# GpSimd copies gather indices ahead of a wait, and scatter indices between two gathers, in a mixture-of-experts kernel

### What does this kernel compute?

```python
x = x + _L0_xattn_ref(_layernorm(x), ctx_1024, ctx_1024, wq, bq, wk, bk, wv, bv)   # 16 heads
x = x + _L0_ffn_ref(_layernorm(x), Wg, bg, W1, b1, W2, b2)

# inside _L0_ffn_ref
gate_scores = softmax(x @ Wg + bg)
topk_scores, topk_idx = top_k(gate_scores, 2)          # then divided by their sum
for e in range(8):
    h = gelu(x @ W1[e] + b1[e])                        # 256 -> 1024
    output += (h @ W2[e] + b2[e]) * combine_w[..., e:e + 1]
```

### What was edited?

The copy of the gather's indices (`get_idx`) moves from behind the wait for `xt_sb` to ahead of it, behind a wait for the previous item's gathers (`gat`). The copy of the scatter's indices (`put_idx`), with its two waits for the previous scatters, moves from behind both gathers to between them. The same instructions are issued otherwise.

```diff
-            def put_rows(k):
+            def copy_put_idx(k):
 
                 for half in range(2):
                     wait_alone(pool, put_s[half], (k - 2) * 16)
                 pool.tensor_copy(put_idx[:], ids_put[:, bass.ds(pool.snap(col_of_put), 2)]).then_inc(put_q, 1)
+                pool.reg_mov(col_of_put, col_of_next)
+
+            def put_rows(k):
+
                 wait_alone(pool, put_q, k - 2)
                 wait_alone(pool, y1_s, k)
                 add_rows(1)
                 wait_alone(pool, y_s, k)
                 add_rows(0)
-                pool.reg_mov(col_of_put, col_of_next)
-
-            def next_rows(k, col):
-                wait_alone(pool, xt_sb, k)
+
+            def item(column):
+
+                k = pool.snap(g)
+                col = pool.snap(column)
+                wait_alone(pool, gat, (k - 1) * 32)
                 pool.tensor_copy(get_idx[:], ids_get[:, bass.ds(col, 2)]).then_inc(idx_s, 1)
                 wait_alone(pool, idx_s, k - 2)
-                get_rows(get_idx)
-
-            def item(column):
-
-                k = pool.snap(g)
-                col = pool.snap(column)
-                next_rows(k, col)
+                wait_alone(pool, xt_sb, k)
+                get_half(0, get_idx)
+                copy_put_idx(k)
+                pool.reg_mov(col_of_next, col)
+                get_half(1, get_idx)
                 put_rows(k)
-                pool.reg_mov(col_of_next, col)
                 pool.reg_add(g, g, 1)
...
             wait_alone(pool, xt_sb, k)
             get_rows(get_idx)
+            copy_put_idx(k)
             put_rows(k)
+            copy_put_idx(k + 1)
             put_rows(k + 1)
             wait_alone(pool, gat, k * 32)
```

More of the change, by code:

```diff
@@ L1581, in put_rows @@
                 add_rows(0)
-                pool.reg_mov(col_of_put, col_of_next)
-            def next_rows(k, col):
-                wait_alone(pool, xt_sb, k)
-                pool.tensor_copy(get_idx[:], ids_get[:, bass.ds(col, 2)]).then_inc(idx_s, 1)
-                wait_alone(pool, idx_s, k - 2)
-                get_rows(get_idx)
             def item(column):
@@ L1593, in item @@
                 col = pool.snap(column)
-                next_rows(k, col)
+                wait_alone(pool, gat, (k - 1) * 32)
+                pool.tensor_copy(get_idx[:], ids_get[:, bass.ds(col, 2)]).then_inc(idx_s, 1)
+                wait_alone(pool, idx_s, k - 2)
+                wait_alone(pool, xt_sb, k)
[3 more added lines that the diff above has]
+                get_half(1, get_idx)
                 put_rows(k)
-                pool.reg_mov(col_of_next, col)
                 pool.reg_add(g, g, 1)
```

### What did one profiled run look like?

The page is one execution under the profiler, slowest core; times in us unless marked ns, Lnnn a source line. Parts: engine busy times, 40 slices in busy tenths (PEclk is TensorE's granted clock), DMA queues, the critical chain, the costliest instruction groups (busy, mean ns, idle before and its releaser), DMA issues.

```text
span 419.2 us, 12707 instructions
## 1 busy us (share of the span) xinstructions
PE 386.1 (92%) x4268; PEld 354.1 (84%) x4269; DVE 294.2 (70%) x830; ACT 238.1 (57%) x520; POOL 168.4 (40%) x198
## 2 busy tenths in 40 slices
PE   3899999989999976999989999999999999999991
PEld 3778888878887865879879999899999989999991
DVE  6468877786788787487746659595959569678660
ACT  3386765555665643447545548474748538566550
POOL 4153211111111112206646556565455555546732
PEclk9999999989999999799999999999999999999996
DMA  7981111111111012137553434545282812222122
GB/s 205 374 305 52 41 39 41 53 40 40 38 62 29 27 28 65 39 103 216 151 166 57 135 49 125 156 125 158 61 228 32 262 22 43 44 42 51 41 40 25
DMA packets 33031, 39.91 MB, mean 95 GB/s; under 512 B 6684, under 2 KB 29160, under 8 KB 32872
## 3 DMA queue, kind: packets, MB, share of 16 engines
q1 hardware_dynamic: 23904, 29.04, 21.3%
q0 software_dynamic: 8448, 10.16, 13.4%
q10 hardware_dynamic: 648, 0.31, 0.3%
HBM read 31.03 MB, written 10.03 MB: 98 GB/s over the span
## 4 chain that ended last, share of the span: by engine, by line
PE 50%; issue 16%; DVE 14%; DMA 9%; POOL 5%; ACT 2%; POOLq 2%; ACTq 0%; DVEq 0%
DMA out<-yw,put_idx 9%; PE ps L675 5%; PE ps L678 5%; PE ps L679 5%; PE ps L648 5%; PE ps L649 4%; PE ps L653 4%; DVE negmax L998 4%; PE ps L700 2%; PE ps L459 2%; PE ps L492 2%; PE ps L465 2%; PE ps L483 2%; DVE hT_hi L1410 2%; PE ps L498 2%
## 5 line engine op out<-in xcount | busy, mean ns | idle before, releaser
L906 ACT ACTIVATE h_chunk<-ps,bias_now 128x256 f32<-128x256 f32 x160 | 72.8, 473 | 90.5 <-PE ps L653 60.5
L1535 POOL DMA_INDIRECT out<-yw,put_idx x44 | 75.1, 1707 | 31.4 <-issue 23.2
L675 PE MATMUL ps<-w_hi,hT_lo 128*128 128x256 f32 x280 | 81.7, 292 | 1.9 <-DVE hT_lo L1412 0.8
L678 PE MATMUL ps<-w_lo,hT_hi 128*128 128x256 f32 x280 | 78.2, 279 | 0.0
L679 PE MATMUL ps<-w_hi,hT_hi 128*128 128x256 f32 x280 | 78.1, 279 | 0.0
L648 PE MATMUL ps<-xT_hi,w_hi 128*128 128x256 f32 x240 | 62.1, 282 | 0.0
L649 PE MATMUL ps<-xT_hi,w_lo 128*128 128x256 f32 x240 | 61.4, 279 | 0.0
L675 PEld LDWEIGHTS ps<-w_hi,hT_lo 128*128 128x128 f32 x280 | 52.5, 188 | 5.7 <-DVE hT_lo L1412 5.5
L1412 DVE TENSOR_TENSOR hT_lo<-h_chunk,hT_hi 128x512 fp32r<-128x512 f32 x80 | 55.4, 693 | 2.8
L825 ACT ACTIVATE pT<-ps 128x512 f32<-128x512 f32 x64 | 33.0, 603 | 35.8 <-PE ps L498 35.8
L678 PEld LDWEIGHTS ps<-w_lo,hT_hi 128*128 128x128 f32 x280 | 52.7, 188 | 0.0
(11 more groups left out here) (194 smaller groups left out, 722.6 us busy)
## 6 DMA issues: line engine op xcount, KB each, us to landing
w_raw<-in_L_ffn_W SPq DMA_DIRECT2D x18, 1024.0 KB, 5.8
ctxT<-in_ctx SPq DMA_DIRECT2D x16, 128.0 KB, 2.2
out<-x SPq DMA_DIRECT2D x16, 128.0 KB, 1.7
token_table<-xn SPq DMA_DIRECT2D x16, 128.0 KB, 1.7
x_all<-in_x SPq DMA_DIRECT2D x1, 1536.0 KB, 9.7
b_bc<-in_L_ffn_b SPq DMA_DIRECT2D x1, 1024.0 KB, 14.8
out<-yw,put_idx POOLq DMA_INDIRECT x44, 3.9
rows<-token_table,get_idx POOLq DMA_INDIRECT x40, 3.0
```

The lines of the kernel that those rows point to most:

```text
L675: m = pe.matmul(y, h_lo_f, w2_hi[par][:, f, :], start=(f == 0), stop=False)
L678: pe.matmul(y, h_hi_f, w2_lo[par][:, f, :], start=False, stop=False)
L906: act.activation(h_chunk[:, f % 4, :], ps[:, HB[f % 4], 0:ITEM], ACT.Gelu_apprx_tanh, bias=bias_now[par][:, f:f + 1]).then_inc(h_act, 1)
L1535: pool.indirect_dma_start(out_rows, bass.IndirectOffsetOnAxis(put_idx[:, half:half + 1], 0), yw[half][:], None, bounds_check=N - 1, oob_is ...
```

### How long did it take before?

| What | Before |
|---|---|
| Time, median of 3 runs | 421.12 us (416.96 to 421.71) |
| The profiled execution's own time | 420.91 us |
| Span of the profiled execution | 419.2 us |
| TensorE matmul busy | 386.1 us (92%) |
| VectorE busy | 294.2 us (70%) |
| ScalarE busy | 238.1 us (57%) |
| GpSimd busy | 168.4 us (40%) |
| Scatter issues on GpSimd | 44, 1707 ns each |
| Gather issues on GpSimd | 40, 1066 ns each |
| Issue to landing, median | scatter 3.9 us, gather 3.0 us |

### What did the forecast say?

The prediction took TensorE to bound the kernel where the change acts. A gain of 4 us, less 2 us for the second gather's new wait, left about 2 us: 419.0 us, between 414.5 and 423.0.

### Did it help?

The kernel now needs 1.5% more time.

The changed kernel takes 424.15 us (median of 4 runs, 423.94 to 429.16), the kernel before 419.88 us (416.96 to 421.71): a ratio of 1.0147, with a 95% interval of 1.0075 to 1.0218. It is slower by some 1.5%, 4.3 us by the medians; the interval lies above 1 and reaches just past 2%.

The account below looks back on a forecast made before the run.

Parts of the forecast that it names:

- TensorE bounds the item stage, and its idle 4.94 us are about all that a shorter GpSimd path can give back: TensorE between 190 and 405 us: busy 37.05 of 40 us, then 173.01 of 175 us, so 4.94 us idle caps the gain.
- About 1.7 us less on GpSimd's path for each item: GpSimd, each item: about 0.18 + 0.84 us less before the gather and 0.73 us less before the scatter, mostly slack.
- the 1.02 us that it counted ahead of the gather: GpSimd, before each item's gather: about 0.18 + 0.84 us falls away with the index copy done ahead of the wait.
- the share that it counted as gain (4 us before deductions): VectorE's scatter waits, 21.4 us, shorten by 15 us in all; TensorE's idle 4.94 us, partly other waits, limits the gain to 4.
- The moved wait takes 1 to 2 us off the gain: Second gather, now behind the previous item's scatters: late landings delay rows for TensorE's transposes, 1 to 2 us off the gain.
- The strongest way to the other side: Second gather late by 1.5 us in six items, transposes waiting for all: 9 us on, 2 off, 428 us; no separate chance given.
- The chance of staying within 2%: Whole kernel: 0.85 for a time within 2% of before, against 0.10 for faster and 0.05 for slower by over 2%.

### Why was the prediction wrong?

The main cause of the slowdown: the copy of the scatter's indices brought its wait with it, the wait for the landing of the previous item's scatters (the stores that add its results to the output). It now stands ahead of the second of the two gathers that load an item's rows (an item is 256 tokens of one expert), and TensorE needs that gather's rows next: its transposes waited 11.8 us for rows where it had been 2.5 us. The wait alone, added to the kernel before with nothing moved, took it from 419.69 to 432.23 us (ratio 1.0309, 1.0237 to 1.0381). With the scatter's copy and its wait put back behind both gathers, and the rest of the change in place, the kernel took 419.05 us (ratio 0.998, 0.9939 to 1.0022).

- *TensorE bounds the item stage, and its idle 4.94 us are about all that a shorter GpSimd path can give back.* No run gave more for a shorter path: with the copy of the gather's indices alone moved, 419.05 us against 419.69 us is no gain that can be measured. But the bound was too tight, for busy time holds waits too. With the loads of the expert weights cut to a fraction of their bytes, the kernel before went from the first item's transposes to the last's in 203.7 us instead of 210.1 us, and of these 6.4 us TensorE's idle time gave 2.2 and its busy time 4.2 (205.85 to 201.64 us, for 1703 and 1704 matmuls in the trace at a granted clock of 1.00). What its weight loads waited for `hT_lo`, the low part of the hidden values that VectorE makes, went with it, in the kernel before and with the small loads:

```profile
PEld ps L675 <- DVE hT_lo L1412: 5.5, 17, 0.7
PEld ps L675 <- DVE hT_lo L1412: 0.2, 1, 0.2
```

- *About 1.7 us less on GpSimd's path for each item.* For the scatter this was right: it was issued 0.30 us behind what stood ahead of it where it had been 1.03 us. Of the 1.02 us that it counted ahead of the gather, 0.68 us came with that copy alone moved (0.83 us from the end of the split, for which the gather has to wait, to its issue; 1.51 us before). It was slack, as the prediction said of most items, and the share that it counted as gain (4 us before deductions) did not come. VectorE's waits for scatters did fall, from 21.4 to 11.6 us, but TensorE's waits for rows rose by 9.3 us.
- *The moved wait takes 1 to 2 us off the gain.* This is the step that failed. The mechanism was named, and the 2.85 us wait for late scatters was read from the trace, but its price was taken as a deduction from a gain. The changed kernel's transposes waited 9.3 us more, and TensorE's idle time between 190 and 405 us rose by 7.6 us, from 4.94 to 12.52 us. The trace of before held what was needed. In one item the second gather was issued at 211.90 us, and the transposes were already waiting for its rows:

```profile
216.47 0.66 PE L633 MATMUL ps<-ident,rows 128*128 128x128 f32 x4 [1.29 <-DMA rows<-token_table,get_idx]
```

  The copy of the scatter's indices, behind its wait of 2.85 us, started at 215.74 us. A gather put behind that copy, with the 3.0 us that one takes to land at the median, is by this estimate some 2 us late or more for transposes that already wait, and that comes out as idle time of the engine that sets the end.
- *The strongest way to the other side.* The prediction's main rival was this mechanism, with the second gather late by 1.5 us in six items, 9 us in all, and 428 us as the outcome. The sum of the waits came out almost so, 9.3 us more, but fewer and longer: by the trace the second gather was held at four items, 3.53, 3.49, 1.30 and 1.97 us, the first two in a row. The time stayed below 428 us; from the first item's transposes to the last's the traces differ by 5.6 us. One thing that went the other way is that wait of TensorE's weight loads for `hT_lo`, 0.3 us in the changed kernel where it had been 5.5 us. It is 0.4 us in the kernel before with the wait added too, so it is no gain of the moved copies; it seems that where TensorE waits for rows, it waits less for VectorE, which no run tried by itself. The measured time, 424.15 us, lies between the forecast and the rival's outcome, and past the range's 423.0 us. The chance of staying within 2% fell on the right side by the ratio of 1.0147, not clear of noise, since its interval reaches 1.0218; and this owes something to luck, for the same wait without the gather's copy moved took the kernel to 432.24 us, past 2%.
- *What the prediction did not have:* the granted clock. In the changed kernel TensorE stood idle for 3.84 us ahead of the transposes at 217.55 us, and the next stretch ran at about half:

```profile
217.50:220.80 3.30, 3.25 (x16) 3.25 (x17) 0.94 (x3) 1.66 (x4) 1.54 (x2) 0.52 0.38 40
220.80:225.00 4.20, 4.20 (x37) 4.20 (x37) 0.48 (x1) 0.00 (x0) 3.06 (x4) 1.00 0.24 64
```

  The column behind GpSimd's count is the granted clock: 0.52, which is the lower of the two levels (1.2 GHz, not 2.4), then 1.00. A matmul takes 0.21 us in the first stretch and 0.12 us in the second. At the full clock those 16 instructions would take about half of their 3.25 us, so by this estimate this one gap cost some 1.6 us on top of itself. The Trainium skill ("TensorE: Matmul & The Clock Gate", Part 1) says that the clock falls when TensorE idles and comes back with activity; the trace agrees, 1.00 ahead of the gap (204.3 to 207.0 us), 0.52 behind it.

Why scatters were late: with the loads of the expert weights cut to a fraction of their bytes the longest landing fell from 8.2 to 5.2 us in the kernel before, and the changed order cost nothing measurable (412.94 us against 411.51 us, with intervals that cover one another). The Trainium skill ("DMA: Bandwidth & Descriptors", Issuing engines are not separate DMA queues) says that transfers of all issuing engines run on the same 16 DMA engines and interleave; these runs agree, since only the size of another engine's loads was changed. The changed kernel's trace fits this item by item: three of the four waits ahead of a second gather ended at 212.6, 266.3 and 336.5 us, at the end of stretches of 6 to 8 us in which the mean busy share of the DMA engines was 0.9 or more (206 to 214, 258 to 266 and 330 to 336 us), each behind two weight loads issued some 3 us apart or less. Of the 10 us that the small loads took off the kernel before, 6.4 us lie in the item stage; the rest lies ahead of it in the profiled executions, where the mean granted clock was 1.00 with the small loads and 0.97 without, so that part is no effect of these scatters.

Partly open: how much of the loss is idle time and how much the clock, and why the changed kernel loses less than either kernel with the wait but with the gather's copy in its old place (432.23 and 432.24 us). No run holds the clock still, but the traces give an estimate. Between 190 and 410 us the granted clock falls short of 1.00, summed over stretches of 10 us, by 3.4 us in the changed kernel, by 5.1 us in the kernel before with the wait added, by 8.5 us in the changed kernel with the gather's copy back in its old place, and by nothing in the kernel before. From the first item's transposes to the last's the changed kernel took 215.7 us, and with the gather's copy back 222.6 us; 2.1 us more of idle time and those 5.1 us more of clock make up the 6.9 us, as far as single traces go. Why the waits there are longer was not tried by itself. For the kernel before with the wait added it stays open: its profiled execution, 429.62 us, was the fastest of four, and took 217.3 us between the same two points.

### What carries over to other kernels?

When a small instruction is moved up, what moves is its wait: ask what stands behind the new place in the same engine's order, and whether the engine that sets the end needs it next. Price such a wait by the late landings (here up to 8.2 us, while weights load), not by the median of 3.9 us, and as a new wait of the bounding engine, not as a deduction from a gain that was slack. When an engine's busy share is near 1, ask too what its busy time hides: here 4.2 us of it went when the loads did. Put work that an item's successor needs, here both gathers, ahead of any wait that only this item's store needs.

### What did the runs show of the hardware?

- With only a wait added between the two gathers of an item, GpSimd stood still for 5.85 us in one item, TensorE was idle for 5.6 us and then ran at a granted clock of 0.50 for the next 3.3 us; such waits cost 12.5 us of 420 in all (3.1%), while moving an index copy off GpSimd's path ahead of the gathers (0.7 us in one item) gave nothing measurable.
- Two gathers that were 1.34 us apart at issue were 6.88 us apart (211.14 and 218.02 us) with nothing between them but the wait for another transfer's landing.
- A scatter of 128 KB took 3.9 us to land at the median and up to 8.2 us while the weights were loading; with small loads it was the same at the median and 5.2 us at the most.
